# Relative attention: two scalings of the input's norm, on VectorE or on GpSimd

**Profiler page.** The page is one execution under the profiler, slowest core; times in us unless marked ns, Lnnn a source line. Parts: engine busy times, 40 slices in busy tenths (PEclk is TensorE's granted clock), DMA queues, the critical chain, the costliest instruction groups (busy, mean ns, idle before and its releaser), DMA issues. The chain is left out here.

```text
span 3507.6 us, 78934 instructions
## 1 busy us (share of the span) xinstructions
PE 3040.1 (87%) x28744; PEld 2155.6 (61%) x28744; DVE 2276.9 (65%) x4783; ACT 1678.9 (48%) x3240; POOL 536.7 (15%) x741
## 2 busy tenths in 40 slices
PE   6997999999999997998997799989986999947771
PEld 6886555555555555666775466656654877736661
DVE  5997566666666654676876466656653999944556
ACT  3775555555555551333443244434433888832441
POOL 0000011111111110000001000000000144445551
PEclk9998999999999997999998799999997999967996
DMA  7000544444444420000000333323321777754557
GB/s 189 0 0 6 180 135 128 129 128 139 141 141 141 141 90 1 1 0 1 0 0 6 73 65 65 65 59 65 66 55 55 227 228 232 232 164 119 150 152 242
DMA packets 322710, 351.66 MB, mean 100 GB/s; under 512 B 104649, under 2 KB 298321, under 8 KB 322353
## 3 DMA queue, kind: packets, MB, share of 16 engines
q1 hardware_dynamic: 181696, 173.66, 18.8%
q10 hardware_dynamic: 127776, 141.34, 13.4%
q0 software_dynamic: 13008, 33.56, 2.7%
HBM read 109.49 MB, written 207.08 MB: 90 GB/s over the span
## 5 line engine op out<-in xcount | busy, mean ns | idle before, releaser
L1876 DVE TENSOR_REDUCE x_top<-x_scores 112x4 f32<-112x1500 f32 x128 | 219.9, 1718 | 244.5 <-PE x_scores L1730 241.2
L1093 ACT ACTIVATE x_probs<-x_held,x_minus_top 112x488 f32<-112x488 f32 x256 | 177.5, 694 | 264.4 <-DVE x_minus_top L1150 264.4
L767 POOL TENSOR_TENSOR x_rstd<-x_var,g_minus_half 112x1 f32<-112x1 f32 x128 | 77.9, 609 | 1459.9 <-DVE x_var L763 971.8
L999 PE MATMUL x_ring<-w_xkv,x_kv 128*122 128x512 f32 x512 | 233.4, 598 | 15.8 <-ACT x_k L885 15.1
L992 PE MATMUL x_ring<-x_kv,w_xkv 128*128 128x488 f32 x512 | 240.1, 592 | 0.0
L1837 ACT ACTIVATE x_probsT<-x_scores 125x1792 f32<-125x1792 f32 x96 | 159.7, 1664 | 144.6 <-PE x_scores L1749 144.6
L1144 DVE SCALAR_TENSOR_TENSOR x_held<-x_scores,x_keep 112x976 f32<-112x976 f32 x128 | 150.4, 1175 | 111.1 <-PE x_scores L1012 104.1
L885 ACT ACTIVATE x_v<-x_ring 122x512 f32<-122x512 f32 (+1 forms) x224 | 109.8, 506 | 232.4 <-PE x_ring L999 181.4
L999 PEld LDWEIGHTS x_ring<-w_xkv,x_kv 128*122 128x122 f32 x512 | 92.0, 185 | 137.5 <-issue 94.2
L992 PEld LDWEIGHTS x_ring<-x_kv,w_xkv 128*128 128x128 f32 x512 | 87.1, 189 | 125.5 <-issue 125.4
L2890 POOL DMA_INDIRECT expert_replies<-m_rows,m_reply_of x143 | 141.6, 990 | 119.5 <-ACT m_rows L2992 54.8
(11 more groups left out here) (421 smaller groups left out, 7508.2 us busy)
## 6 DMA issues: line engine op xcount, KB each, us to landing
expert_slots<-d_empty ACTq DMA_DIRECT2D x32, 3612.0 KB, 14.3
by_position<-r_by_position SPq DMA_DIRECT2D x64, 784.0 KB
r_bias<-by_position SPq DMA_DIRECT2D x64, 392.0 KB
m_rows<-expert_slots SPq DMA_DIRECT2D x143, 129.0 KB
x_kq_swapped<-x_kq_raw ACTq DMA_DIRECT2D x64, 243.5 KB, 3.6
x_slots<-x_kq SPq DMA_DIRECT2D x512, 30.4 KB
m_rows<-expert_replies SPq DMA_DIRECT2D x32, 448.0 KB, 8.3
w_ctx<-in_ctx SPq DMA_DIRECT2D x32, 375.0 KB
```

The lines of the kernel that those rows point to most:

```text
L999: ins = nc.tensor.matmul(bank[0:XCK, :], self.kv[:, f, i * XCK:(i + 1) * XCK], W["xkv"][:, f, 512:1024], start=(f == 0), stop=(f == DC - 1))
L1093: nc.scalar.activation(self.probs[u % 4][0:T, :], self.held[m % 2][0:T, i, :], ACT.Exp, scale=self.scale, bias=self.minus_top[0:T, m % 2, ...
L1876: nc.vector.tensor_reduce(self.top[0:T, g, :], self.scores[0:T, :].rearrange("t (a c) -> t a c", c=512)[:, :, 0:S2], AX_X, ALU.max).then_i ...
```

**Starting point.**

| what | value |
|---|---|
| time, median of 3 runs (lowest to highest) | 3505.99 us (3504.09 to 3515.26) |
| the profiled execution's own time | 3509.36 us |
| its span in the profile | 3507.6 us |
| granted TensorE clock, mean | 0.943 of full |
| busy over the span: TensorE, VectorE, ScalarE, GpSimd | 3040.1, 2276.9, 1678.9, 536.7 us |
| the first transposes of the relative attention's `xn` start, the last | 2690.9 us, 3056.1 us |

**Computes.**

```python
def _layernorm_plain(x):                 # norm of the stream, no gain
    return (x - mean(x)) / sqrt(var(x) + 1e-5)

src = _layernorm_plain(x)                # kernel: S2, "l_stream"
x = _layernorm(src, ln1_g, ln1_b)        # kernel: xn, then xT with gain and bias
q, k, v = x @ wq, x @ wk, x @ wv         # 16 heads of 16
p = pe @ wp
ac = einsum('bihd,bjhd->bhij', q, k)
bd = einsum('bihd,phd->bhip', q, p)[:, :, i, i - j + S - 1]
att = softmax((ac + bd) * scale)
src = src + einsum('bhij,bjhd->bihd', att, v) @ wo
# then a second norm of src, the router's top 4 of 32 experts, and the experts
```

**Modification.** GpSimd takes over `scale` and `again`. VectorE did `scale` in one operation with two scalar operands per row, (x - mean) * rstd, and `again` in one product with a scalar per row; GpSimd does them as three tensor-tensor operations on 112x256 elements, in which the column is broadcast along the row: a difference, a product in place, and a product for the second norm. A new semaphore `scaled` counts the first two. VectorE waits on it ahead of the statistics of the next batch and ahead of the sum that reads `S2`.

```diff
@@ -2149,6 +2149,7 @@
         self.norm = self.allocate_norm(sb, sem)
         self.square, self.eps, self.rstd2 = sb("square", [P, 1]), sb("eps", [P, 1]), sb("rstd2", [P, 1])
         self.eps_set, self.powered, self.rstd2_ready = sem("eps_set"), sem("powered"), sem("rstd2_ready")
+        self.scaled = sem("scaled")
         self.xn, self.xT = sb("xn", [P, D]), [sb(f"xT{i}", [P, DC, T]) for i in range(N)]
         self.q = [sb(f"q{i}", [P, 2, DC, T]) for i in range(N)]
         self.k = [sb(f"k{i}", [P, DC, T]) for i in range(N)]
@@ -2215,6 +2216,17 @@
             pool.wait_ge(self.powered, b * 3 + 3)
             gp.tensor_tensor(self.rstd2[0:T, :], self.square[0:T, :], self.G["half"][0:T, 0:1],
                              ALU.pow).then_inc(self.rstd2_ready, 1)
+        elif name == "scale":
+            X, S = self.X[0:T, b, :], self.G["S2"][0:T, b, :]
+            gp.tensor_tensor(S, X, n.mv[0:T, 0:1].to_broadcast([T, D]), ALU.subtract).then_inc(self.scaled, 1)
+            pool.wait_ge(self.scaled, 2 * b + 1)
+            gp.tensor_tensor(S, S, n.rstd[0:T, 0:1].to_broadcast([T, D]), ALU.mult).then_inc(self.scaled, 1)
+        elif name == "again":
+            S = self.G["S2"][0:T, b, :]
+            self.reuse(pool, "xT", b)
+            pool.wait_ge(self.scaled, 2 * b + 2)
+            pool.wait_ge(self.rstd2_ready, b + 1)
+            gp.tensor_tensor(self.xn[0:T, :], S, self.rstd2[0:T, 0:1].to_broadcast([T, D]), ALU.mult).then_inc(self.xn_ready, 1)
         elif name in ("copy0", "copy1"):
 
             c = int(name[4])
@@ -2315,13 +2327,11 @@
     def dve(self, dve, name, b, par, c, body, chain):
         nc, ring, X, S = self.nc, self.ring, self.X, self.G["S2"]
         if name == "stats":
+            at_least(dve, self.scaled, 2 * b)
             self.norm_stats(self.norm, X[0:T, b, :], chain)
         elif name == "scale":
-            chain.link(self.norm_scale(dve, self.norm, b, S[0:T, b, :], X[0:T, b, :]))
+            pass
         elif name == "again":
-            self.reuse(dve, "xT", b)
-            dve.wait_ge(self.rstd2_ready, b + 1)
-            nc.vector.tensor_scalar(self.xn[0:T, :], S[0:T, b, :], self.rstd2[0:T, :], None, ALU.mult).then_inc(self.xn_ready, 1)
             if isinstance(b, int) and b == 0:
                 for i in range(self.plan.turns):
                     nc.vector.memset(self.v[i][:], 1.0).then_inc(self.set_up, 1)
@@ -2351,6 +2361,7 @@
             self.dve_back(dve, b, c, body, chain)
         elif name == "project":
             bank = ring.take(dve, c, body)
+            dve.wait_ge(self.scaled, 2 * b + 2)
             ring.freed(nc.vector.tensor_tensor(S[0:T, b, :], bank[0:T, 0:D], S[0:T, b, :], ALU.add), c)
         elif name in Dispatch.DVE:
             self.dispatch.dve(dve, name, b, c, chain)
```

**Outcome.** New time over old: 1.0057, so slower.

| | before | after |
|---|---|---|
| time, median of 10 runs (lowest to highest), us | 3506.78 (3499.99 to 3519.69) | 3529.08 (3521.84 to 3535.05) |
| ratio to before, 95% interval | 1 | 1.0057 (1.0041 to 1.0073) |
| the profiled execution's time, and its span, us | 3509.36, 3507.6 | 3525.07, 3523.3 |
| granted TensorE clock, mean | 0.943 | 0.944 |
| busy: TensorE, VectorE, ScalarE, GpSimd, us | 3040.1, 2276.9, 1678.9, 536.7 | 3031.8, 2267.4, 1679.0, 622.7 |

The kernel became 0.57% slower, about 20 us, and the relative attention alone lengthened by 18.2 us between its first and its last transpose of `xn`. What comes behind kept its length: from the last transpose to the end it is 451.5 us before and 450.0 us after.

The account below looks back on a forecast made before the run. TensorE was taken to bound the early frames, giving next to nothing, with VectorE and TensorE both nearly full later; about 24 later frames at 0.6 us gave 14 us, so 3492 us, range 3479 to 3509.

Parts of the forecast that it names:

- What bounds the stage: Relative attention: TensorE limits early frames (58.77 of 60 us busy); with router dispatch work, VectorE has 56.41, TensorE 56.13.
- What VectorE's relief is worth: Later relative-attention frames: VectorE loses two operations per batch, about 0.8 us; counted 0.6 us in about 24 frames, 14 us.
- What GpSimd's operations take: GpSimd's three new norm operations per batch: 0.52 us each, 1.7 us in all with the waits between.
- The normed tile should therefore not be late, and GpSimd has the room: Later frame: GpSimd's three end near 2916.2; VectorE delivered its version at 2916.40, TensorE transposed it at 2917.49.
- The strongest way to the other side: GpSimd operations take twice the estimate or share a resource with VectorE; 24 frames give some 12 us, 3518 us; slower 0.16.

**Why the prediction was wrong.**

The forecast was 3492 us, 14 us faster; the kernel took 3529.08 us against 3506.78, a ratio of 1.0057 (1.0041 to 1.0073), some 20 us slower. The main cause of the outcome: whenever one of GpSimd's products begins during VectorE's subtraction of the row maxima, an operation of 2.02 us with both tensors in SBUF, the product stands still until the subtraction has ended and needs another 0.47 us. It then lasts 2.2 to 2.5 us in place of 0.61. That happens 15 times, the normed tile comes up to 1.9 us later each time, and TensorE's wait for it grows from 7.2 to 31.1 us. With the subtraction replaced by a reduction of the same length and one tensor operand, and the softmax left out, the changed kernel took 3493.53 us where the original took 3499.83, although 19 products began during that reduction and none was stretched; the same replacement in the original changed nothing (ratio 0.9997).

The Trainium skill (SBUF — State Buffer, section "Who interferes with whom") states that a VectorE instruction with two SBUF inputs contends with a GpSimd instruction that reads SBUF, and that one with at most one such input, outside the two-port modes, doesn't. This case's traces agree: all 15 products that began during the subtraction were stretched, none of the 19 that began during the reduction was.

Point by point:

- **What bounds the stage.** The forecast said that TensorE bounds the early frames and that VectorE's part counts once the router's work has joined in. That held in the main: the early stretch from 2720 to 2780 us has TensorE busy for 58.77 us before and 58.73 after, and 17.5 of the 18.2 us lost lie behind the transpose of the thirteenth tile, at 2816 to 2817 us. VectorE's part began to count later than assumed, though: from the seventh to the tenth tile, where the router's first steps already run, both kernels take 10.32 us a frame.
- **What VectorE's relief is worth.** Counted was 0.6 us in each of 24 late frames, 14 us. Where no product is stretched (the scatter moved behind the three products, 3492.65 us against 3499.83, ratio 0.9983 with 0.9970 to 0.9996), four late frames take 48.23 us where they took 50.47, which is 0.56 us a frame, but over the last 19 intervals between transposes, from the thirteenth tile on, it is 8.2 us or 0.43 a frame. So both factors were too high: the scatters begin only in the fourteenth of 32 frames, and before it there is little to gain. In all the relief is worth 6 to 7 us by ratio and medians, half of the 14 counted.
- **What GpSimd's operations take.** Estimated from a product of 512 columns were 0.52 us each and 1.7 us for three. They take 0.61 us, and 2.06 us from the first start to the last end. In the frame shown the tile would still have been ready at 2908.56, with TensorE free for it at 2909.32. This term was too low by a fifth. It didn't make the tile late by itself, but it helped to bring the two operations together: with 0.52 us each, the last product would have begun about 0.2 us ahead of the subtraction in that frame, an estimate from the starts there.
- **The step that failed** is "The normed tile should therefore not be late, and GpSimd has the room". It added up durations as if the two engines were independent, and it held GpSimd's new list against VectorE's old one. The forecast had the last product end near 2916.2 and did not look at what VectorE runs at that time. In the frame that it used, the last product would have begun near 2915.9, as it begins 4.66 to 4.70 us after the power operation (L767) in most late frames after the change, and run until about 2916.5. The subtraction stands there at 2916.32.

```profile
2911.22 0.60 POOL L767 TENSOR_TENSOR r_rstd<-r_var,g_minus_half 112x1 f32<-112x1 f32 x1
...
2916.32 2.02 DVE L2348 TENSOR_TENSOR r_biased<-r_biased,r_tops 112x1792 f32<-112x1792 f32 x1
...
3075.78 2.02 DVE L2348 TENSOR_TENSOR r_biased<-r_biased,r_tops 112x1792 f32<-112x1792 f32 x1
3075.98 2.64 POOL L1998 DMA_INDIRECT expert_slots<-r_rows,d_slot_of  x1 [0.30 <-issue]
```

- That alone would have left the product 0.4 us ahead and undisturbed, since a GpSimd operation that is nearly done when the subtraction begins isn't stretched (the 8 new ones that had up to 0.23 us left took 0.61 to 0.63 us; this one would have had some 0.2 left). It is VectorE's own relief that closes the gap: without its two operations the subtraction begins 4.66 us after the power operation (2903.29 to 2907.95 in the frame shown after the change) and no longer 5.10 (2911.22 to 2916.32), just when the last product begins. Other late frames of the kernel before have 4.5 to 6.1 us; in 15 of the 19 the subtraction came after the 4.7 at which the last product would begin.
- The last two lines of that fence, all of it from the timeline of the kernel before, show that the warning was there to be read: a scatter issued by GpSimd, 0.94 us at the median, took 2.64 us beside the subtraction and ended 0.82 us after it. Eight scatters of that trace began during a subtraction, and all ended 0.80 to 0.82 us after it.
- **The strongest way to the other side** was named: GpSimd and VectorE share a resource, the tile comes 1.6 us later, 3518 us, with a chance of 0.16 for slower. The kind was right. It is GpSimd's operation that is stretched and hardly VectorE's (the subtraction lasts 2.02 us before, 2.02 at the median and 2.11 at most after), and the time was 11 us more than that. The 12 us priced there were 24 frames of 0.5 us; by the forecast's own figures a tile at 2916.2 plus 1.6 us is only 0.3 us behind the transpose at 2917.49. In the frame shown after the change TensorE waited 1.27 us.

The books over four late frames, from the starts of the power operation that opens each batch on GpSimd, in the kernel before:

```profile
2898.93 0.57 POOL L767 TENSOR_TENSOR r_rstd<-r_var,g_minus_half 112x1 f32<-112x1 f32 x1 [2.34 <-DVE r_var L763]
...
2949.40 0.57 POOL L767 TENSOR_TENSOR r_rstd<-r_var,g_minus_half 112x1 f32<-112x1 f32 x1 [2.18 <-DVE r_var L763]
```

and after:

```profile
2903.29 0.57 POOL L767 TENSOR_TENSOR r_rstd<-r_var,g_minus_half 112x1 f32<-112x1 f32 x1 [1.65 <-DVE r_var L763]
...
2957.65 0.57 POOL L767 TENSOR_TENSOR r_rstd<-r_var,g_minus_half 112x1 f32<-112x1 f32 x1 [1.88 <-DVE r_var L763]
```

That is 50.47 us before and 54.36 after. Three stretched products lie between (2.49, 2.35 and 2.28 us), 5.3 us over three undisturbed ones; 54.36 less 5.3 is 49.1, near the 48.23 us of the kernel that avoids them. Over the stage, all 15 add 26.4 us; less the 10.6 us by which the kernel without stretched products is shorter between its first and last transpose (354.6 against 365.2 us), that gives 15.8, where the profiles show 18.2. The 10.6 us compare single executions; with the 7 us that the medians give for the relief the sum is 19.4. What lies between is not divided further.

**What to carry to other kernels.**

Moving work to an idle engine is priced by what the other engine runs at that moment, not by the idle engine's busy share: lay the new operations on the timeline as it will be once the other engine is relieved, since its later operations come forward, and look for VectorE operations with two tensors in SBUF during which one of the new operations would begin. Here such an operation added 1.6 to 1.9 us to a GpSimd product of 0.61. Where the meeting can't be avoided, let it hit something nobody waits for: with one scatter moved behind the products the same change went from 0.57% slower to 0.17% faster.

**What the runs showed of the hardware.**

- The stretching isn't in proportion to the overlap: GpSimd's product ended 0.46 to 0.48 us after VectorE's subtraction wherever in it the product had begun (from its start to 0.37 us later). It hardly worked during the overlap.
- It depends on the operands in SBUF, not on the engine's load. In the changed kernel 23 of the three new GpSimd operations began during VectorE's sum of a PSUM tile and an SBUF tile (2.02 us) and 44 during its reduction of one SBUF tile (2.02 us), and all took 0.61 to 0.63 us.
- Who begins first matters. The other way it is mild: where the subtraction began with 0.17 us of a GpSimd operation left (2879.09), it took 2.07 us instead of 2.02, and the GpSimd operation its usual 0.62.
- GpSimd's indirect DMA instruction is held up as well. In the kernel with one scatter moved behind the products, 20 of them began during a subtraction, lasted 1.66 to 2.79 us and ended 0.81 to 0.89 us after it; the mean of all scatters from 2830 to 3050 us was 1.30 us against 0.97 in the kernel before. It isn't peculiar to the subtraction either: with the subtraction replaced by the reduction, four scatters began 0.13 to 0.27 us into a comparison of the router's with two tensors in SBUF (L2115, 112x512, 0.68 us), lasted 1.23 to 1.37 us and ended 0.81 to 0.82 us after it. The Trainium skill (SBUF — State Buffer, "Who interferes with whom") infers that a `tensor_tensor` doesn't hold up the generation of descriptors. Here the indirect DMA instruction as a whole was held up; it also takes the tile of slot numbers (`d_slot_of` in its row), and whether it waits in reading that or in generating descriptors isn't shown, so the inference is neither borne out nor refuted.
